# Written-out programs in a new order for a Perceiver block, with the context split before its transpose

## The chip, the cores and the metric

The kernel runs on one core of a Trainium2 chip. The core's engines work side by side, each through a program of its own in that program's order: TensorE (PE, matrix products and transposes, results in PSUM), VectorE (DVE), ScalarE (ACT), GpSimd (POOL, which reads and writes SBUF) and SyncE (SP, here the issuer of nearly all transfers). They meet at semaphores. The metric is the device time of the core in microseconds, the median of several runs; lower is better.

## The reference

32 sequences of 32 rows of 256 channels (x) read a context of 257 rows of 192 channels each. Three parts follow one another, each on the layer norm of the result so far.

```python
x = x + xattn(layernorm(x), ctx, mask)    # 16 heads of 16, keys and values from ctx
x = x + attn(layernorm(x), ...)           # retention with decay, gate, and a gelu branch beside it
x = x + ffn(layernorm(x), ...)            # 256 -> 1024 -> 256, weights made ternary

def xattn(x, context, mask):
    q, k, v = x @ Wq, context @ Wk, context @ Wv           # split into 16 heads
    attn = softmax(where(mask, q k^T * hd**-0.5, -max))    # 32 x 257 for each head
    return (attn @ v) @ Wo
def attn(x, ...):
    x_ = x / max(norm(x) * C**-0.5, 1e-8) * rms_w
    q, k, v, ff = split(x_ @ w_qkvff.T)                    # q, k rotated by position
    y = groupnorm(((q k^T) * hd**-0.5 * decay) @ v) * gn_w + gn_b
    return x + gelu(ff) @ w_ff.T + (silu(x @ w_gated.T + b_gated) * y) @ w_proj.T + b_proj
def ffn(x, ...):
    return gelu(x @ ternary(W1).T + b1) @ ternary(W2).T + b2
```

## The kernel before

**Tiling.** The 32 sequences form eight tiles of four (T = 8, TB = 4), 128 rows each. Batch n = 4t + b is sequence b of tile t.

**A batch's chain.** SP loads the 256 x 192 context of a batch in two transfers (load_context, L351): all 192 channels, and the last 64 once more, to fill a second block of 128. `context_transposed` (L459) turns them on PE in float32: four 128x128 transposes into the PSUM tile p_ct. `context_high` (ACT, L850) copies p_ct to half precision (c_hi), `context_low` (DVE, L1040) takes the remainders (c_lo, and one half of c_hi). `keys` (L470) and `values` (L487) are ten f16 products each into one PSUM tile p_kv, each followed by a high copy on ACT and a low part on DVE (k_hi, k_lo, v_s). `scores` (L499, two head groups at a time) goes to p_s, `mask_scores` (DVE) masks and takes the row maximum, `exps` (ACT) the exponentials into prob; `probs_transposed` (L513) turns them on PE into p_pt, ACT and DVE split them into p_hi and p_lo, `attend` (L527) multiplies by the values into p_o, `output_taken` (DVE) takes the result, `output_scaled` (POOL) scales it. `queries`, `last_key` and `last_value` are small POOL steps. The 257th context row is treated apart.

**A tile's chain.** All these stages go through the two banks of one PSUM tile, r0 and r1 (p_r in the rows): OT and WO (attention output; DVE adds the residual to x1 and takes statistics), norm and rms norm (DVE and POOL in turns, with a sum of squares on ACT), TR (L613, transpose), QK, GA, VR, FFN (projections), T2 (L676), ST (L685), Y (L698) for the retention, `y_rstd_` (POOL), YT (L716), ACCff (L708) and ACC (L722) for its output, then T3 (L568), Ha, Hb (L601, L608) and O2 (L655) for the last part. The number after a stage is the tile it works on.

**What sets the order.** Every engine walks steps t = 0 to 10. A step has 20 slots, five for each batch, and in each slot stand the batch's parts by a fixed rule and the tile's stages by tables (PE_PLAN, ACT_PLAN, DVE_PLAN, POOL_PLAN): a stage is written as (slot, lag), so step t has OT of tile t-1 in slot 8 and ST of tile t-2 in slot 4. Preparing the weights (weights, ternary) is spread over steps 0 and 1. Steps 0 to 2 and 7 to 10 are written out, steps 3 to 6 are a loop on every engine, whose waits compare with values computed in registers. Since every engine runs in order, a wait holds back all that stands behind it.

Of the kernel before, what the change touches and what calls it, by code (L numbers as in the profile page):

```python
# [43 lines left out]
G, A = 4, 4  # L44
# [14 lines left out]
PASSED = {}  # L59
# [26 lines left out]


JOBS = {0: {3 + i: ("qkvff", i) for i in range(6)} | {9: ("gated", 0), 12: ("means", 0)},
        1: {0: ("w1", 0), 1: ("w1", 1), 2: ("w2", 0), 3: ("w2", 1), 4: ("wff", 0), 10: ("proj", 0)}}
ORDER = [(step, slot) for step in JOBS for slot in JOBS[step]]  # L90
JOB_COUNT = {place: number for number, place in enumerate(ORDER)}
TERNARY = {13: (0, 0), 14: (0, 1), 16: (1, 0), 17: (1, 1)}
FIRST_STEP = {15: "XT", 16: "Q"}


def job_of(t, slot, inside):

    if not inside and (t, slot) in JOB_COUNT:
# [1537 lines left out]
```

## Time and profile before

| | us |
|---|---|
| device time, median of 3 runs | 430.41 (429.18 to 430.82) |
| the profiled execution's own time | 430.6 |
| its span, first to last instruction | 428.8 |
| PE busy | 345.6 (81%) |
| DVE busy | 307.8 (72%) |
| ACT busy | 230.7 (54%) |
| POOL busy | 214.6 (50%) |
| PE weight loads (beside the products) | 270.2 (63%) |

The busy time of PE includes the drain of each product, which overlaps the next one. No engine is full over the span, but PE stands at 8 to 9 tenths in most slices; the last seven slices are emptier on all engines. DMA is busy in the first 60 us (weights) and nearly idle later. Times in the views count from the start of the span.

### The profile page before, as it was taken

The page shows a single profiled execution, that of the slowest core. Times are in us where ns is not written, and L with a number is a line of the kernel's source. Part 1 is how long each engine was busy: PE and PEld are TensorE (multiplying, and loading weights), DVE is VectorE, ACT ScalarE, POOL GpSimd, SP SyncE. Part 2 cuts the span into 40 slices and gives each one's busy share as a digit, 9 for nine tenths or more (in the row PEclk, how much of TensorE's full clock was granted, in tenths as well). Part 3 has the DMA queues.
Part 4 walks back from the last instruction along what each step waited for, and adds up shares of the span by engine and source line. Part 5 has one row for each costly group of instructions (what it writes and reads, how often), then busy time and mean ns, then how long its engine had stood idle before and what let it go on. Part 6 is the DMA issues. An engine that isn't in the chain of part 4 may idle for free.

```text
span 428.8 us, 12436 instructions
## 1 busy us (share of the span) xinstructions
PE 345.6 (81%) x4084; PEld 270.2 (63%) x4084; DVE 307.8 (72%) x918; ACT 230.7 (54%) x602; POOL 214.6 (50%) x366
## 2 busy tenths in 40 slices
PE   2988779878898889898989898989898887575545
PEld 1656557656676777676767676867676666354424
DVE  2347997887889698969896988698969894543421
ACT  2248747548554955495558555855586558013102
POOL 2040393446275637564755475556554546336432
PEclk9969889989899999999999999999999999679967
DMA  6297491112111211121112111211100000000000
GB/s 175 71 316 177 101 207 35 33 32 57 33 32 33 57 33 34 44 57 31 31 43 55 31 31 43 55 31 31 43 19 15 14 2 2 14 0 2 15 0 13
DMA packets 41734, 21.90 MB, mean 51 GB/s; under 512 B 21376, under 2 KB 40800, under 8 KB 41696
## 3 DMA queue, kind: packets, MB, share of 16 engines
q1 hardware_dynamic: 41392, 21.15, 19.3%
q8 instruction: 21, 0.34, 0.3%
q10 hardware_dynamic: 304, 0.26, 0.2%
q14 instruction: 17, 0.14, 0.1%
HBM read 20.30 MB, written 1.10 MB: 50 GB/s over the span
## 4 chain that ended last, share of the span: by engine, by line
PE 31%; DVE 20%; issue 19%; ACT 18%; POOL 9%; DMA 1%; DVEq 1%; ACTq 1%; POOLq 1%; SPq 0%
ACT w_n L907 4%; DVE o_raw L1091 3%; ACT prob L871 3%; DVE k_lo L1037 3%; ACT p_hi L847 3%; ACT L871 2%; PE p_kv L492 2%; PE p_pt L523 2%; POOL qbd_hi L1431 2%; DVE p_lo L1037 1%; PE p_r L704 1%; POOL qbd_lo L1431 1%; PE p_r L628 1%; DVE st L1209 1%; PE p_r L714 1%
## 5 line engine op out<-in xcount | busy, mean ns | idle before, releaser
L871 ACT ACTIVATE prob<-sm,neg_max 128x257 f32<-128x257 f32 x128 | 63.8, 506 | 0.1
L1037 DVE SCALAR_TENSOR_TENSOR p_lo<-p_pt,p_hi 128x512 f16<-128x512 f32 x64 | 44.0, 688 | 22.0 <-ACT p_hi L847 21.6
L847 ACT ACTIVATE p_hi<-p_pt 128x512 f16<-128x512 f32 x64 | 38.1, 595 | 35.4 <-PE p_pt L523 35.3
L1069 DVE CUSTOM_DVE_ANT_0 sm<-p_s,mask_b 128x257 f32<-128x257 f32 x128 | 48.9, 420 | 0.8 <-PE p_s L510 0.5
L523 PE MATMUL p_pt<-ident,prob 128*128 128x128 f32 x256 | 39.7, 278 | 1.4 <-DVE p_lo L1037 1.1
L847 ACT ACTIVATE v_s<-p_kv 128x512 f16<-128x512 f32 x32 | 19.3, 602 | 27.9 <-PE p_kv L496 27.9
L540 PE MATMUL p_o<-v_s,p_hi 128*128 128x64 f16 x256 | 30.5, 197 | 1.4 <-DVE p_lo L1037 1.2
L523 PEld LDWEIGHTS p_pt<-ident,prob 128*128 128x128 f32 x256 | 28.7, 142 | 3.7 <-issue 2.1
L541 PE MATMUL p_o<-v_s,p_hi 128*128 128x64 f16 x256 | 30.2, 196 | 0.0
L542 PE MATMUL p_o<-v_s,p_lo 128*128 128x64 f16 x256 | 30.2, 196 | 0.0
L1415 POOL TENSOR_TENSOR o_sum<-o_raw,last_pv 128x128 f32<-128x128 f32 x16 | 7.3, 455 | 45.5 <-DVE o_raw L1091 36.0
L1091 DVE COPY o_raw<-p_o 32x64 f32<-32x64 f32 x128 | 27.1, 212 | 3.0
L540 PEld LDWEIGHTS p_o<-v_s,p_hi 128*128 128x128 f16 x256 | 23.7, 100 | 8.8 <-issue 7.6
L1037 DVE SCALAR_TENSOR_TENSOR v_s<-p_kv,v_s 128x512 f16<-128x512 f32 x32 | 21.9, 685 | 9.4 <-ACT v_s L847 9.4
L492 PE MATMUL p_kv<-wkv_hi,c_hi 128*128 128x256 f16 x64 | 19.0, 297 | 10.9 <-DVE k_lo L1037 10.7
L1451 POOL TENSOR_TENSOR w_t<-w_n,w_t 128x512 f16<-128x512 f32 x16 | 18.5, 1154 | 18.2 <-DVE w_t L1158 18.2
L1037 DVE SCALAR_TENSOR_TENSOR k_lo<-p_kv,k_hi 128x512 f16<-128x512 f32 x32 | 22.2, 694 | 4.2 <-ACT k_hi L847 3.4
L871 ACT ACTIVATION_READ_ACCUMULATOR prob<-sm,neg_max 128x1 f32 x128 | 25.1, 196 | 0.0
L847 ACT ACTIVATE k_hi<-p_kv 128x512 f16<-128x512 f32 x32 | 19.1, 597 | 10.8 <-PE p_kv L484 10.7
L541 PEld LDWEIGHTS p_o<-v_s,p_hi 128*128 128x128 f16 x256 | 23.8, 100 | 0.5
L542 PEld LDWEIGHTS p_o<-v_s,p_lo 128*128 128x128 f16 x256 | 23.7, 100 | 0.0
L1514 POOL TENSOR_TENSOR y_rstd<-y_ve,halves 128x16 f32<-128x16 f32 x8 | 23.3, 2918 | 0.7
(222 smaller groups left out, 1212.0 us busy)
## 6 DMA issues: line engine op xcount, KB each, us to landing
ctx_s<-in_ctx SPq DMA_DIRECT2D x32, 192.0 KB, 2.8
mask_b<-mask_dram SPq DMA_DIRECT2D x32, 64.2 KB, 3.1
ctx_s<-in_ctx SPq DMA_DIRECT2D x32, 64.0 KB, 2.8
w_n<-in_w SPq DMA_DIRECT2D x2, 1024.0 KB, 9.2
qkvff_n<-in_qkvff SPq DMA_DIRECT2D x1, 1280.0 KB, 6.2
xq<-in_x SPq DMA_DIRECT2D x8, 128.0 KB, 2.8
xr<-in_x SPq DMA_DIRECT2D x8, 128.0 KB, 3.0
out<-y_out SPq DMA_DIRECT2D x8, 128.0 KB, 2.7
```

Source lines behind the costliest of these rows:

```text
L492: mm(o, c_hi[:, par, j, :], wkv_hi[:, 2, :], start=True, stop=False)
L523: last = nc.tensor.transpose(p_pt[:, at:at + P], prob[:, par, 2 * pair + i, P * j:P * j + P], ident[:, :])
L540: mm(o, p_hi[:, pair, 2 * i + j, :], v_s[:, b, j, g, 0, :], start=(j == 0), stop=False)
L541: mm(o, p_hi[:, pair, 2 * i + j, :], v_s[:, b, j, g, 1, :], start=False, stop=False)
L542: last = mm(o, p_lo[:, pair, 2 * i + j, :], v_s[:, b, j, g, 0, :], start=False, stop=(j == 1))
L847: return nc.scalar.activation(o, i, ACT.Copy, scale=scale)
L871: nc.scalar.activation(prob[:, par, g, :], sm[:, g, :], ACT.Exp, bias=neg_max[:, g:g + 1], scale=-1.0, accum_out=sums[:, b, g:g + 1]).then ...
L1037: return v.scalar_tensor_tensor(out=o, in0=x, scalar=scale, in1=high, op0=ALU.mult, op1=ALU.subtract)
L1069: v.tensor_tensor_reduce(sm[:, g, :], p_s[half][:, 0:M], mask_b[:, b, :], -(HD ** -0.5), HUGE, ALU.add, ALU.min, neg_max[:, g:g + 1]).then ...
L1091: v.tensor_copy(o_raw[rows, par, :, :], own).then_inc(sem("o_taken"), 1)
L1451: g_.tensor_tensor(h_lo[:, part, :], h_g[:, part, :], h_hi[:, part, :], ALU.subtract).then_inc(sem("h_lo_ready"), 1)
L1514: g_.tensor_tensor(y_rstd[:, :], y_ve[:, :], halves[:, 0, :], ALU.pow).then_inc(sem("y_rstd_ready"), 1)
```

## The change

**Order.** The slots and tables are gone. Every engine has a list of one step's stages, written out by hand (`run(stage, t - lag, ...)`), and a dictionary `moved` that takes stages of the first steps and the last ones out of the list and puts them behind another. PE, DVE, ACT and POOL walk steps from -1, so what was start-up code is part of the lists. There is no loop any more, no value in a register and no `PASSED` semaphore. A few waits that the order had given are written out (OT waits for `st_ready`, XT and TR for the weights' jobs, GA for x_hi and x_lo). SP keeps its order.

**Context.** A batch is loaded once, 192 channels. `context_high` (ACT) makes the f16 copy from SBUF as the rows arrive, `context_low` moves from DVE to POOL and writes the remainders beside it (c_16, 384 columns a row); PE turns these six 128x128 blocks in f16, and a new ACT step, `context_taken`, copies the 768 columns to SBUF (c_t). The key and value weights get six blocks instead of four, and the products stay ten of 256 columns for keys and ten for values. `prob` and `wkv32` share memory, so the first `exps` waits until the weights' source is no longer read; f_xn, x2b and y_out lie in qkvff_n.

```diff
+def runner(moved, started):
+    away = {item for items in moved.values() for item in items} | set(started)
+    def play(item):
+        stage, *where = item
+        stage(*where)
+        for other in moved.get(item, []):
+            play(other)
+    def run(stage, u, *where):
+        if 0 <= u < T and (stage, u, *where) not in away:
+            play((stage, u, *where))
+    return run
...
-                sp.dma_start(ctx_s[:, b, :, 0:CC], src).then_inc(sem(f"ctx_in{b}"), 16)
-                sp.dma_start(ctx_s[:, b, :, CC:], src[:, :, P:CC]).then_inc(sem(f"ctx_in{b}"), 16)
+                sp.dma_start(ctx_s[:, b, :, :], d["ctx"][n, 0:MF, :].rearrange("(j p) c -> p j c", p=P)
+                             ).then_inc(sem(f"ctx_in{b}"), 16)
...
             def context_transposed(t, b):
-                need(pe, sem("hi_done"), n)
-                need(pe, sem("lo_done"), 2 * n)
-                for j in range(2):
-                    nc.tensor.transpose(p_ct[:, P * j:P * j + P], ctx_s[:, b, j, 0:P], ident[:, :])
-                for j in range(2):
-                    last = nc.tensor.transpose(p_ct[:, 256 + P * j:256 + P * j + P], ctx_s[:, b, j, P:], ident[:, :])
+                pe.wait_ge(sem("hi_done"), n + 1)
+                pe.wait_ge(sem("lo_done"), n + 1)
+                need(pe, sem("ct_ready"), n)
                 for j in range(2):
+                    for k in range(3):
+                        at = 384 * j + P * k
+                        last = nc.tensor.transpose(p_ct16[:, at:at + P], c_16[:, par, j, P * k:P * k + P], ident16[:, :])
...
             def context_high(t, b):
+                act.wait_ge(sem(f"ctx_in{b}"), 16 * (t + 1))
+                copy(c_16[:, par, :, 0:CC], ctx_s[:, b, :, :]).then_inc(sem("hi_done"), 1)
+            def context_taken(t, b):
                 act.wait_ge(sem("ct_done"), n + 1)
                 need(act, sem("v_done"), n - 1)
+                copy(c_t[:, par, :, :, :].rearrange("p j k n -> p (j k n)"), p_ct16[:, 0:768]
+                     ).then_inc(sem("ct_ready"), 1)
...
-                v.tensor_tensor(c_lo[:, par, :, :], p_ct[:, 0:256].rearrange("p (j n) -> p j n", j=2),
-                                c_hi[:, par, 0:2, :], ALU.subtract).then_inc(sem("lo_done"), 1)
-                v.tensor_tensor(c_hi[64:P, par, 2:4, :], p_ct[64:P, 256:512].rearrange("p (j n) -> p j n", j=2),
-                                c_hi[64:P, par, 2:4, :], ALU.subtract).then_inc(sem("lo_done"), 1)
...
+            def context_low(t, b):
+                n, par = 4 * t + b, b % 2
+                pool.wait_ge(sem("hi_done"), n + 1)
+                g_.tensor_tensor(c_16[:, par, :, CC:], ctx_s[:, b, :, :], c_16[:, par, :, 0:CC], ALU.subtract
+                                 ).then_inc(sem("lo_done"), 1)
```

The order on PE between ACC of tile t-2 and TR of tile t-1 in the middle of a step (p_ct is the context's tile, p_kv that of keys and values, p_s the scores; `x2` stands for two instructions). Before:

```order
1083 L725 MATMUL p_r<-wproj,y_t 128x256 x2
1084 L135 REGISTER_ALU
1085 L508 MATMUL p_s<-k_hi,qbd_hi 128x257
1086 L509 MATMUL p_s<-k_lo,qbd_hi 128x257
1087 L510 MATMUL p_s<-k_hi,qbd_lo 128x257
1088 L135 REGISTER_ALU
1089 L508 MATMUL p_s<-k_hi,qbd_hi 128x257
1090 L509 MATMUL p_s<-k_lo,qbd_hi 128x257
1091 L510 MATMUL p_s<-k_hi,qbd_lo 128x257
1092 L620 MATMUL p_r<-ident,xn 128x128 x2
1093 L622 MATMUL p_r<-ident,xu 128x128 x2
```

The same engine and place now (L700 is ACC, L441 to L445 are keys, L429 the context's transposes), up to the six scores rows 1038 to 1043, behind which TR stands in row 1044:

```order
1026 L700 MATMUL p_r<-wproj,y_t 128x256 x2
1027 L441 MATMUL p_kv<-c_t,wkv_hi 128x256
1028 L442 MATMUL p_kv<-c_t,wkv_lo 128x256
1029 L443 MATMUL p_kv<-c_t,wkv_hi 128x256
1030 L444 MATMUL p_kv<-c_t,wkv_lo 128x256
1031 L445 MATMUL p_kv<-c_t,wkv_hi 128x256
1032 L441 MATMUL p_kv<-c_t,wkv_hi 128x256
1033 L442 MATMUL p_kv<-c_t,wkv_lo 128x256
1034 L443 MATMUL p_kv<-c_t,wkv_hi 128x256
1035 L444 MATMUL p_kv<-c_t,wkv_lo 128x256
1036 L445 MATMUL p_kv<-c_t,wkv_hi 128x256
1037 L429 MATMUL p_ct<-ident,c 128x128 x6
```

Between ACC and TR stood six products; now ten of keys and six transposes stand there as well.

POOL between the retention's variance and the layer norm of the next tile. Before:

```order
161 L1512 TENSOR_SCALAR y_ve<-y_ss 128x16
162 L1514 TENSOR_TENSOR y_rstd<-y_ve,halves 128x16
163 L135 REGISTER_ALU
164 L1431 TENSOR_TENSOR qbd_hi<-q_hi,head_mask 128x2x128
165 L1431 TENSOR_TENSOR qbd_lo<-q_lo,head_mask 128x2x128
166 L135 ISA
167 L1431 TENSOR_TENSOR qbd_hi<-q_hi,head_mask 128x2x128
168 L1431 TENSOR_TENSOR qbd_lo<-q_lo,head_mask 128x2x128
169 L1389 TENSOR_SCALAR var_eps<-mv 128x1
170 L1391 TENSOR_TENSOR rstd<-var_eps,halves 128x1
171 L1444 TENSOR_TENSOR nrm<-sum_sq,halves 128x1
```

And now (L1583 is context_low):

```order
199 L1710 TENSOR_SCALAR y_ve<-y_ss 128x16
200 L1712 TENSOR_TENSOR y_rstd<-y_ve,halves 128x16
201 L1583 TENSOR_TENSOR c<-ctx_s,c 128x2x192
202 L1575 TENSOR_SCALAR var_eps<-mv 128x1
203 L1577 TENSOR_TENSOR rstd<-var_eps,halves 128x1
204 L1601 TENSOR_TENSOR last_pv<-vl,prob_raw 128x64
205 L1642 TENSOR_TENSOR nrm<-sum_sq,halves 128x1
206 L1591 COPY k_hi<-kl_hi 128x2
```

The queries no longer stand between y_rstd and the norm's root; one context_low does.

PE behind the last attention, with the tiles 6 and 7. Before (OT 7, WO 7, ACCff 6, YT 6, ACC 6, TR 7):

```order
1653 L551 MATMUL p_r<-ident,o_c 64x64 x8
1654 L565 MATMUL p_r<-wo,o_t 128x256 x2
1655 L714 MATMUL p_r<-wff,ff_g 128x256 x4
1656 L551 MATMUL p_r<-ident,y_n 64x64 x8
1657 L725 MATMUL p_r<-wproj,y_t 128x256 x2
1658 L620 MATMUL p_r<-ident,xn 128x128 x2
```

And now:

```order
2622 L512 MATMUL p_r<-ident,o_c 64x64 x8
2623 L530 MATMUL p_r<-wo,o_t 128x256 x2
2624 L512 MATMUL p_r<-ident,y_n 64x64 x8
2625 L689 MATMUL p_r<-wff,ff_g 128x256 x4
2626 L700 MATMUL p_r<-wproj,y_t 128x256 x2
2627 L594 MATMUL p_r<-ident,xn 128x128 x2
```

YT stands ahead of ACCff now; the rest of this stretch keeps its order on PE.

## Rows read from the trace of the kernel before

**Rows 1.** Windows: start:end, length, busy us (count) PE PEld DVE ACT POOL, clock, DMA.

```profile
0.00:22.30 22.30, 12.33 (x52) 8.59 (x52) 7.01 (x19) 5.50 (x9) 3.92 (x15) 1.00 0.45 120
22.30:62.40 40.10, 30.82 (x264) 23.15 (x264) 31.11 (x89) 25.06 (x66) 17.09 (x29) 0.85 0.80 200
62.40:101.60 39.20, 34.69 (x402) 27.67 (x400) 31.15 (x97) 24.43 (x66) 18.36 (x41) 0.93 0.17 43
101.60:145.30 43.70, 38.58 (x486) 30.47 (x484) 35.39 (x108) 27.03 (x71) 24.46 (x44) 0.96 0.17 44
...
189.00:232.50 43.50, 38.67 (x504) 31.04 (x504) 36.24 (x110) 27.26 (x73) 25.44 (x45) 1.00 0.16 40
...
319.40:369.60 50.20, 41.16 (x559) 31.72 (x558) 38.88 (x115) 29.96 (x79) 25.24 (x38) 0.98 0.03 10
369.60:428.80 59.20, 33.45 (x328) 24.52 (x328) 19.58 (x53) 9.84 (x27) 23.86 (x27) 0.78 0.02 6
```

**Rows 2.** PE's waits from 163.3 to 206.8 us: total us, times, longest.

```profile
PE p_r L620 <- DVE x L1256: 1.4, 1, 1.4
PE p_r L704 <- DVE st L1209: 1.0, 1, 1.0
PE p_r L661 <- DVE scratch L1176: 0.9, 1, 0.9
PE p_r L628 <- DVE f_lo L1133: 0.8, 1, 0.8
```

**Rows 3.** Groups by line, the context's steps: busy us, mean ns.

```profile
L847 ACT ACTIVATE c_hi<-p_ct 128x512 f16<-128x512 f32 x32 | 19.3, 604 | 7.7 <-PE p_ct L467 7.6
L1046 DVE TENSOR_TENSOR c_hi<-p_ct,c_hi 64x256 f16<-64x256 f32 x32 | 13.7, 428 | 1.0
L1044 DVE TENSOR_TENSOR c_lo<-p_ct,c_hi 128x256 f16<-128x256 f32 x32 | 13.4, 418 | 8.5 <-ACT c_hi L847 8.4
```

**Rows 4.** Chain of work, the context's transposes: start us, length us.

```profile
240.92 0.22 PE p_ct L465 x2
241.14 0.23 PE p_ct L467 x2
```

**Rows 5.** Timeline of PE: start us, length us.

```profile
66.94 0.62 PE L769 MATMUL p_r<-ident,w_t 128*128 128x128 f16 x8
67.40 0.61 PE L523 MATMUL p_pt<-ident,prob 128*128 128x128 f32 x4
```

**Rows 6.** Groups by line, bounds for the new ACT and POOL steps.

```profile
L1451 POOL TENSOR_TENSOR w_t<-w_n,w_t 128x512 f16<-128x512 f32 x16 | 18.5, 1154 | 18.2 <-DVE w_t L1158 18.2
L1474 POOL TENSOR_TENSOR x_res<-x,xn 128x256 f32<-128x256 f32 x8 | 6.2, 779 | 0.0
L920 ACT ACTIVATE squares<-xn 128x256 f32<-128x256 f32 x8 | 3.3, 418 | 27.9 <-DVE xn L1140 27.9
```

**Rows 7.** Timeline of the first 24 us.

```profile
8.18 1.23 DVE L1037 SCALAR_TENSOR_TENSOR wkv_lo<-wkv,wkv_hi 128x1024 f16<-128x1024 f32 x1
11.64 0.47 PE L797 MATMUL p_r<-last_t,wkv 128*128 128x32 f32 x2
15.71 0.69 PE L582 MATMUL p_r<-ident,xnq 128*128 128x128 f32 x2
18.32 1.74 PE L589 MATMUL p_r<-xq_t,wq 128*128 128x128 f32 x8
```

**Rows 8.** Chain of work behind the last attention.

```profile
377.69 3.41 PE p_r L714 x8
381.11 0.86 PE p_r L551 x16
```

**Rows 9.** Timeline of PE where the loop goes back.

```profile
188.85 0.22 PE L598 MATMUL p_r<-f_lo,w 128*128 128x128 f16 x1
189.00 0.29 PE L508 MATMUL p_s<-k_hi,qbd_hi 64*128 64x257 f16 x2
```

**Rows 10.** One line of DVE: ns min/median/max.

```profile
L1233 DVE TENSOR_TENSOR y_n<-y_ctr,y_rstd x8: 393/469/887, 123.8 to 409.9; 128x256 f32<-128x256 f32 x8
```

More of the change, by code:

```diff
@@ L88 @@
[L88 to L98, printed above, removed]
-        return JOB_COUNT[t, slot], *JOBS[t][slot]
-    return None
@@ L103, in placed @@
-def placed(t, b, later, inside):
-    tile, place = t + (b + later) // TB, (b + later) % TB
-    return (tile, place) if inside or 0 <= tile < T else None
-def due(plan, slot, t, inside):
-    first = not inside and t == 0
-    if first and FIRST_STEP.get(slot) in [name for stages in plan.values() for name, _ in stages]:
-        yield FIRST_STEP[slot], 1
-    for name, lag in plan.get(slot, []):
-        if first and name in FIRST_STEP.values():
-            continue
-        if inside or 0 <= t - lag < T:
-            yield name, t - lag
@@ L121, in run_steps @@
-def run_steps(engine, step):
-    for t in range(3):
-        step(t)
-    with engine.Fori(3, T - 1) as t:
-        step(t, True)
-    for t in range(T - 1, T + 3):
+def runner(moved, started):
[9 more added lines that the diff above has]
+    return run
@@ L128, in run_steps @@
+def run_steps(engine, step):
+    for t in range(T + 3):
         step(t)
 def need(engine, semaphore, value):
-    if isinstance(value, int) and value <= 0:
-        return
-    engine.wait_ge(semaphore, value)
+    if value > 0:
+        engine.wait_ge(semaphore, value)
 def apart(engine, *waits):
-    waits = [w for w in waits if not (isinstance(w[1], int) and w[1] <= 0)]
     for semaphore, value in waits:
-        engine.wait_ge(semaphore, value)
-    if any(not isinstance(value, int) for _, value in waits):
-        engine.sem_inc(PASSED[engine], 1)
+        need(engine, semaphore, value)
@@ L603, in Ha @@
                 pe.wait_ge(sem("f_lo_ready"), u + 1)
-                if not (isinstance(u, int) and u + 1 == T):
+                if not (u + 1 == T):
                     pe.wait_ge(sem("vr_ready"), u + 2)
@@ L608, in Hb @@
             def Hb(u):
-                if not (isinstance(u, int) and u + 1 == T):
+                if not (u + 1 == T):
                     pe.wait_ge(sem("ff_g_ready"), u + 2)
@@ L655, in O2 @@
             def O2(u):
-                if not (isinstance(u, int) and u + 1 == T):
+                if not (u + 1 == T):
                     pe.wait_ge(sem("qk_t_ready"), u + 2)
@@ L716, in YT @@
             def YT(u):
[L718 removed]
+                more = u + 1 < T
                 apart(pe, (sem("y_n_ready"), u + 1), (sem("x1_ready"), u + 2 if more else 0))
@@ L844, in _ @@
+            for t in range(-1, T + 3):
+                step(t)
         @blk.scalar
@@ L1030, in _ @@
+            for t in range(-1, T + 2):
+                step(t)
         @blk.vector
         def _(dve):
-            PASSED[dve] = sem("dve_passed")
             v = nc.vector
@@ L1381, in _ @@
+            for t in range(-1, T + 3):
+                step(t)
         @blk.gpsimd
         def _(pool):
-            PASSED[pool] = sem("pool_passed")
             g_ = nc.gpsimd
@@ L1585, in tables @@
+            for t in range(-1, T + 2):
+                step(t)
 def tables():
```

754 lines of the change are left out of this document (488 added, 266 removed).

## The prediction

> **What bounds the kernel now.** I read the busy times by stretch first [rows 1]. The first scores of tiles 0, 1 and 2 start at 22.3, 62.4 and 101.6 us; from then on a tile takes 43.4 to 43.7 us, in the written-out step 2 as in the looped ones (the row from 189.0 stands for four of them, tiles 3 to 6). Tile 7 takes 50.2 us up to the end of the last attention, and a tail of 59.2 us follows. In a steady tile PE is busy for 38.67 of 43.5 us, DVE for 36.24, ACT 27.3, POOL 25.4. So PE stands first and DVE close behind, but neither is full: PE lacks 4.8 us in each tile. The list of PE's waits in one tile [rows 2] says what it waits for. The four longest, 1.4, 1.0, 0.9 and 0.8 us, are all in p_r, in the tile's chain: TR for the sum and norm ahead of it, Y for DVE's decayed scores, O2 for DVE's copy behind T2, a projection for f_lo. None of them is a lack of an engine. The next stage of one tile's chain stands on PE too soon behind the last one, and what it waits for is elsewhere in a queue. In the steady tiles the order is thus worth up to 4.8 us a tile, and beneath it lies what the engines must do.
>
> **The context's path, part by part.** *DVE* loses context_low, 0.418 + 0.428 us a batch [rows 3], 3.4 us a tile: 36.2 becomes 32.8. *PE*: four float32 transposes start 0.11 us apart (two in 0.22, then two in 0.23 [rows 4]), 0.45 us a batch. Eight f16 ones start at 66.94 and what follows them at 67.40 [rows 5], 0.0575 each; six are 0.35. That gives 0.10 a batch, 0.4 a tile, 3.2 in all. *ACT*: c_hi's 0.604 us [rows 3] goes. The new copy has 384 columns, between 0.418 for 256 [rows 6] and 0.604 for 512: 0.50. context_taken has 768 columns, between 0.604 and, in proportion, 0.91: 0.82, since 256 columns more cost about 0.2 there. Together +0.72 a batch, 2.9 a tile: ACT at 30.2. *POOL*: 384 columns lie between 0.779 for 256 and 1.154 for 512 [rows 6]: 0.95, +3.8 a tile, POOL at 29.2. All of ACT's and POOL's addition lies beneath PE's 38.3 as long as the order keeps a batch's copy, remainder and transposes apart; if that cover is gone, the price is a wait on PE up to four times a tile. The loads lose the repeated 64 channels, while key and value weights grow by half; neither is on the path after the start.
>
> What POOL does can also slow DVE, where both read SBUF. y_n takes 0.393 us at best, 0.469 in the median and 0.887 once [rows 10]. With 3.8 us more of POOL a tile against 25.4 this grows by a seventh; even if y_n always took 0.89 it would be 0.4 us a tile, on an engine with 5 us to spare. I set 0. The Trainium skill (GPSIMD Engine Reference, section Specifications) says that POOL shares its SBUF interfaces with VectorE and that they contend where DVE reads two SBUF inputs. By that rule DVE's two-input steps on SBUF would all stretch, and the tile would still be PE's.
>
> **The steady tiles.** PE busy 38.67 - 0.4 = 38.3 is what is left if no wait is. I then walked the lists of all four engines through one step, adding up durations, to see whether a product's input is ready when PE comes to it. TR now stands behind ten key products and six transposes more, about 1.4 us; on DVE and POOL the queries (four products of POOL, 0.6 us each) no longer stand ahead of the norm's root. Y has seven groups ahead of it where it had two; YT comes some 8 us of PE work behind Y, against y_rstd's path; T3 comes 9 us behind ACC. In this walk DVE ends each step 2 to 4 us ahead of PE, and the four waits of [rows 2] are gone or below 0.5. POOL is the tightest: its o_c for OT, the root y_rstd and the context's remainder each come within 1 us of need. I keep 0.4 us of the 4.8, and so take 38.7 us a tile. Bounds: 37.5, if drains counted as busy are filled as well, and 41.3, if half of the waits stay. Five tiles (2 to 6) were 217.8 us (101.6 to 319.4) and become 193.5.
>
> **The start.** Up to the first scores PE now needs the f16 parts. POOL takes the mask first and then the remainder, done near 9.1; wkv_low grows from 1.23 [rows 7] to 1.85 and now stands ahead of last_taken, which so ends near 10.4. The float32 products for the last rows take 4.1 us as before (11.64 to 15.71), XT 0.6, Q 1.7 [rows 7], keys 2.1 and their two copies 1.3; with the hops the first scores come at 20.7 instead of 22.3. Bounds 19.7 and 22.3.
>
> **Tiles 0 and 1.** In both DVE has 31.1 us of work [rows 1] and PE 30.8 and 34.7, within 40.1 and 39.2 us, with the weights' work among it. DVE's relief is 3.4 us a tile, and the waits are of the kind above. I take 37.0 and 36.5; bounds 35 each, and 40 and 38.
>
> **Tile 7.** PE is busy for 41.2 of 50.2 us and DVE for 38.9 [rows 1]. Nothing new comes in behind it, so its scores and transposes stand apart and wait for each other. The new lists pull TR, QK, GA and VR of tile 6 and T3 and FFN between its batches. Adding up the products from its first scores to its last attention gives 37.5 us, and DVE's steps about as much. I take 44.0; bounds 42 and 48.
>
> **The tail** keeps its order on PE but for YT ahead of ACCff. ACCff took 3.41 us at half clock, then YT 0.86 and two DVE steps of 0.43 before ACC [rows 8]; now YT and those run ahead of it and beside it. That is 1.7 us: 59.2 becomes 57.5, bounds 56 and 59.2. Everything else there is a chain of single steps that the change leaves.
>
> **The sum.** 20.7 + 37.0 + 36.5 + 193.5 + 44.0 + 57.5 = 389.2 us. The profiled execution has 1.8 us around its span (430.6 against 428.8) and stands 0.2 from the median: 391 us, 9% less than now.
>
> **The rivals.**
> *Half of the waits stay.* The lists fix an order that only fits if every step has the length it was laid out for; a single late POOL result moves all behind it. Then the five tiles take 41.3 us, tile 0 and 1 39 each, tile 7 46: 13 + 4.5 + 2 more, 411 us. For it: POOL within 1 us of need at three places. Against: the walk, and DVE's lower load.
> *PE stands at the context's transposes, and it gets slower.* Each waits for POOL's remainder, which stands in POOL's queue behind waits for q_mv, mv and f_mv from DVE. POOL would be late four times a tile. The gain is some 39 us over about seven tiles, 5.6 a tile, so it decides from 1.4 us for each of the four; at 2 us it is 56 us, 447 us. Against: two of the four remainders in each tile are made a whole batch or more ahead of use, and POOL has 9 us a tile free.
> *The order changes nothing*, because PE's 38.67 in truth hides DVE's limit and new waits replace the old: only PE's 3.2 us and the tail's 1.7 go, 425 to 431 us.
> *The loop was the cost.* At the way back the last product of one pass and the first of the next start 0.15 us apart [rows 9], and looped tiles take no longer than the written-out tile 2. So I give writing out nothing; if a pass did lose something it cannot exceed its 4.8 us of PE idle, three ways back, 14 us: 377. The Trainium skill (Runtime: NRT & Kernel Launch, section Instruction fetch mechanics) says that a taken branch outside the fetched pages stalls the engine, and that unrolled code avoids it. By that rule there would be such a gain; the trace does not show it on PE.
>
> **How the numbers follow.** Forecast, 377 to 402 us: 0.66. Half of the waits, 402 to 420: 0.20. Slower, above 432: 0.06. No change: 0.05, of which 0.03 lie within 0.5% and 0.02 just below. The loop's gain, below 380: 0.03. The low bounds add up to 19.7 + 70 + 187.5 + 42 + 56 + 1.8 = 377; the high ones to 22.3 + 78 + 206.5 + 48 + 59.2 + 1.8 = 416. Some 8 in 10 lie between 377 and 412. A difference of 0.5% is about what the measurement can tell from none: faster 0.91, same 0.03, slower 0.06.
>
> **What would show it.** The distance of first scores between tiles 3 and 6 is 38.7 us with PE busy for at least 38; DVE is busy for 33 of it and POOL for 29. PE's waits for DVE in p_r fall below 1 us a tile in sum. If instead PE waits at context_transposed for context_low, the second rival holds; if DVE's or POOL's waits move to p_lo and v_s with PE's idle above 3 us, the first. The f16 copy should take 0.5, context_taken 0.8, context_low 0.95 us. The first scores come near 20.7, the tail lasts 57 to 58 us. The forecast is wrong if a tile takes over 41.3 us, or if a step of the walk is much longer than I took it, context_low on POOL before all.

## The result and the profile after

| | before | after |
|---|---|---|
| time, median (lowest to highest) | 429.8 us (428.8 to 430.8), 4 runs | 390.6 us (389.4 to 390.9), 4 runs |
| ratio, 95% interval | | 0.908 (0.906 to 0.910) |
| span of the profiled execution | 428.8 us | 388.6 us |
| granted clock over the span | 0.944 | 0.939 |

The 391 us that were forecast are met, but by terms that miss in both directions. The busy times of the changed kernel by stretch, as in [rows 1], are these (each engine's busy us, the granted clock, DMA share, GB/s). A stretch ends where the first scores of the next tile start. The row from 170.1 is tile 4; those of tiles 5 and 6 read like it (38.2 and 38.1 us).

```profile
core 0: us, PE busy (x) PEld busy (x) DVE busy (x) ACT busy (x) POOL busy (x), PEclk, DMA share, GB/s
0.00:22.40 22.40, 9.76 (x40) 6.56 (x41) 5.58 (x14) 6.41 (x10) 7.78 (x17) 1.00 0.44 121
22.40:64.95 42.55, 32.44 (x284) 24.28 (x285) 30.56 (x82) 28.13 (x71) 22.41 (x32) 0.88 0.76 193
64.95:95.10 30.15, 29.37 (x371) 24.08 (x372) 27.05 (x88) 25.46 (x67) 15.91 (x36) 1.00 0.11 29
95.10:131.80 36.70, 36.54 (x507) 30.54 (x506) 32.27 (x102) 30.38 (x73) 28.52 (x52) 1.00 0.16 42
131.80:170.10 38.30, 37.65 (x512) 31.17 (x512) 34.12 (x102) 29.81 (x77) 29.02 (x49) 1.00 0.14 40
170.10:208.30 38.20, 37.56 (x511) 31.10 (x512) 34.09 (x102) 29.77 (x77) 28.92 (x49) 1.00 0.15 42
284.60:328.60 44.00, 41.18 (x591) 32.83 (x590) 38.58 (x111) 31.45 (x84) 30.58 (x44) 1.00 0.04 12
328.60:388.60 60.00, 37.77 (x330) 27.06 (x328) 19.88 (x53) 9.74 (x27) 25.54 (x30) 0.69 0.02 5
```

| part | before | forecast (bounds) | after |
|---|---|---|---|
| start to first scores | 22.3 | 20.7 (19.7 to 22.3) | 22.4 |
| tile 0 | 40.1 | 37.0 (35 to 40) | 42.55 |
| tile 1 | 39.2 | 36.5 (35 to 38) | 30.15 |
| tiles 2 to 6 | 217.8 | 193.5 (187.5 to 206.5) | 189.5 |
| tile 7 | 50.2 | 44.0 (42 to 48) | 44.0 |
| tail | 59.2 | 57.5 (56 to 59.2) | 60.0 |
| sum | 428.8 | 389.2 | 388.6 |

In a steady tile PE is now busy for 37.6 of 38.2 us. Its list of waits there has two entries left. Of the four of [rows 2] only Y's, for st, is among them:

```profile
engine line waited for: us in total, times, longest us
PE p_r L679 <- DVE st L1316: 0.4, 1, 0.4
PE p_kv L453 <- DVE k_lo L1153: 0.2, 1, 0.2
```

The new steps of the context's path cost what was taken for them, 0.81, 0.51 and 0.96 us in the mean. Their groups, two of ACT and one of POOL (line, engine, operation, out<-in, shape, count | busy us, mean ns | idle before):

```profile
L891 ACT ACTIVATE c_t<-p_ct 128x768 f16<-128x768 f16 x32 | 25.8, 806 | 3.1 <-PE p_ct L429 3.1
L891 ACT ACTIVATE c<-ctx_s 128x384 f16<-128x384 f32 x32 | 16.5, 514 | 3.4 <-PE p_ct L429 1.9 <-DMA ctx_s<-in_ctx 1.0 <-PE p_r L729 0.5
L1583 POOL TENSOR_TENSOR c<-ctx_s,c 128x384 f16<-128x384 f32 x32 | 30.6, 956 | 5.6 <-ACT c L891 5.5
```

### The profile page after: what moved, and what is told of

It reads as the page before. It is cut to its first block, busy times and chain, and to the rows that moved or that the text cites. A ratio compares the mean times of both kernels' runs of the same rounds, so it can differ in the third digit from the quotient of the medians.

```text
span 388.6 us, 11726 instructions
## 1 busy us (share of the span) xinstructions
PE 337.3 (87%) x4148; PEld 269.9 (69%) x4148; DVE 290.6 (75%) x854; ACT 250.7 (65%) x634; POOL 246.6 (63%) x398
## 4 chain that ended last, share of the span: by engine, by line
PE 58%; DVE 16%; issue 10%; ACT 7%; POOL 6%; SPq 1%; DMA 1%; DVEq 0%; POOLq 0%; ACTq 0%
PE p_pt L484 6%; PE p_r L689 3%; PE p_r L512 3%; PE p_s L469 3%; ACT w_n L961 2%; PE p_ct L429 2%; PE p_r L700 2%; PE p_r L530 2%; DVE sm L1176 2%; PE p_r L569 2%; DVE v_s L1153 2%; DVE p_lo L1153 2%; PE p_kv L441 2%; PE p_r L570 2%; POOL y_rstd L1712 2%
## 5 line engine op out<-in xcount | busy, mean ns | idle before, releaser
L925 ACT ACTIVATE prob_raw<-sm,neg_max 128x257 f32<-128x257 f32 x128 | 64.2, 504 | 5.7 <-DVE neg_max L1176 5.5
L1176 DVE CUSTOM_DVE_ANT_0 sm<-p_s,mask_b 128x257 f32<-128x257 f32 x128 | 50.3, 418 | 10.4 <-PE p_s L471 9.3
L484 PE MATMUL p_pt<-ident,prob_raw 128*128 128x128 f32 x256 | 41.0, 283 | 5.3 <-DVE p_lo L1153 3.5
L484 PEld LDWEIGHTS p_pt<-ident,prob_raw 128*128 128x128 f32 x256 | 28.0, 142 | 13.5 <-ACT prob_raw L925 7.2
L1583 POOL TENSOR_TENSOR c<-ctx_s,c 128x384 f16<-128x384 f32 x32 | 30.6, 956 | 5.6 <-ACT c L891 5.5
L501 PE MATMUL p_o<-v_s,p_hi 128*128 128x64 f16 x256 | 29.4, 194 | 1.0 <-DVE p_lo L1153 0.9
L502 PE MATMUL p_o<-v_s,p_hi 128*128 128x64 f16 x256 | 29.4, 194 | 0.0
L503 PE MATMUL p_o<-v_s,p_lo 128*128 128x64 f16 x256 | 29.4, 194 | 0.0
L891 ACT ACTIVATE c_t<-p_ct 128x768 f16<-128x768 f16 x32 | 25.8, 806 | 3.1 <-PE p_ct L429 3.1
L925 ACT ACTIVATION_READ_ACCUMULATOR prob_raw<-sm,neg_max 128x1 f32 x128 | 24.7, 193 | 0.0
```

The source lines that it names most:

```text
L484: last = nc.tensor.transpose(p_pt[:, at:at + P], prob[:, par, 2 * pair + i, P * j:P * j + P], ident[:, :])
L501: mm(o, p_hi[:, pair, 2 * i + j, :], v_s[:, b, j, g, 0, :], start=(j == 0), stop=False)
L502: mm(o, p_hi[:, pair, 2 * i + j, :], v_s[:, b, j, g, 1, :], start=False, stop=False)
L503: last = mm(o, p_lo[:, pair, 2 * i + j, :], v_s[:, b, j, g, 0, :], start=False, stop=(j == 1))
L891: return nc.scalar.activation(o, i, ACT.Copy, scale=scale)
L925: nc.scalar.activation(prob[:, par, g, :], sm[:, g, :], ACT.Exp, bias=neg_max[:, g:g + 1], scale=-1.0, accum_out=sums[:, b, g:g + 1]).then ...
```

## Experiments

The change has three parts: the loop, the context's path, the order. The first five kernels take them apart. All times are medians. A ratio is to the kernel before as it ran beside that experiment (428.4 to 429.7 us). Lengths of single tiles and waits come from one profiled execution of each kernel.

**The loop alone** (`u1_loop_out`), from the kernel before:

```diff
-    for t in range(3):
-        step(t)
-    with engine.Fori(3, T - 1) as t:
-        step(t, True)
-    for t in range(T - 1, T + 3):
+    for t in range(T + 3):
         step(t)
```

> The kernel before with its loop over tiles 3 to 6 written out, and nothing else. If the loop costs nothing, as the forecast has it, the time stays within 1.5 us of 429.8 and tiles 3 to 6 take 43.4 to 43.7 us each. If fetching or the way back cost something, each of the four tiles gets shorter, by up to its 4.8 us in which PE is idle, and the time falls to between 415 and 425 us.

Measured: 425.2 us, ratio 0.994 (0.989 to 0.9985), just above the 415 to 425 expected of a loop that costs something. A steady tile takes 42.8 us instead of 43.5, and the core executes 11607 instructions instead of 12436. The four waits of [rows 2] are 1.2, 0.8, 0.8 and 0.6 us here; in the kernel before they are 1.4, 1.0, 0.9 and 0.8 in the first looped tile and 1.2, 1.0, 0.9 and 0.8 in the others. So the loop did cost about 0.7 us in each of its four tiles. Neither reading that spoke against it ahead of the runs was a measure of it. Without the loop the same two products start just as far apart as the 0.15 us of [rows 9], so the cost lies inside the pass, not at the way back:

```profile
185.26 0.22 PE L594 MATMUL p_r<-f_lo,w 128*128 128x128 f16 x1
185.41 0.29 PE L504 MATMUL p_s<-k_hi,qbd_hi 64*128 64x257 f16 x2
```

And the written-out tile 2, with which the looped tiles were compared, took its 43.7 us at a granted clock of 0.96, the looped ones theirs at 1.00. Here it runs at 1.00 too and takes 42.5:

```profile
100.10:142.60 42.50, 37.00 (x489) 29.34 (x487) 35.30 (x108) 27.00 (x71) 24.53 (x45) 1.00 0.18 48
```

That the instructions which the loop needs for waits against a register are what lengthens the waits fits the count, but was not tried by itself.

**The order alone** (`u3_order_alone`): the changed kernel with the old path. On PE, ACT and DVE:

```diff
-                nc.tensor.transpose(p_ct16[:, at:at + P], c_16[:, par, j, P * k:P * k + P], ident16[:, :])
+                nc.tensor.transpose(p_ct[:, P * j:P * j + P], ctx_s[:, b, j, 0:P], ident[:, :])
...
-                copy(c_16[:, par, :, 0:CC], ctx_s[:, b, :, :]).then_inc(sem("hi_done"), 1)
+                copy(c_hi[:, par, :, :], p_ct[:, :].rearrange("p (j n) -> p j n", j=4)).then_inc(sem("hi_done"), 1)
...
                 run(ST, t - 2)
+                run(context_low, t, 2)
```

> The changed kernel with the old context path: four float32 transposes, ACT's copy of p_ct, DVE's two subtractions, four weight blocks; the order and the written-out loop stay. Theory 1, the order makes the gain: a tile takes PE's 38.6 us plus 0.5 to 1 us of waits, 39.1 to 39.6, which gives 394 to 398 us. Theory 2, the new order needs DVE's relief, since DVE has 37.5 us to do in each tile: PE waits 2 us and more a tile, 405 us or more.

Measured: 404.8 us, ratio 0.947 (0.944 to 0.951), a steady tile of 40.45 us. That is Theory 2's time (404.8 where 405 or more was expected). PE is idle for 1.9 us of the tile, in many short waits: the longest is 0.6 us, for o_c. The first scores start at 19.3 us here, 3.1 us sooner than in the changed kernel.

**The context's path alone** (`u2_context_alone`), from the kernel with its loop written out. The first try had the copy and the remainder three batches ahead:

```diff
+                    if part == 1 and next3:
+                        context_high(*next3)
...
                     if part == 4 and next2:
-                        context_high(*next2)
+                        context_taken(*next2)
...
+                    if part == 3 and next3:
+                        context_low(*next3)
```

> The kernel before with its loop written out and only the context's path changed: ACT's copy and POOL's remainder stand three batches ahead of the scores, ACT takes the transposes where it made the copy before, the plans of all stages stay. Theory 1, the order makes the waits: only PE's 0.4 us a tile and what its idle 4.8 us lose by DVE's relief go, so a tile stays above 42 us and the time at 420 to 427 us. Theory 2, DVE's load makes the waits, and 3.4 us less on DVE shorten them alone: a tile takes 39.5 to 41 us, the time is 400 to 410 us. Theory 3, POOL's 3.8 us more a tile come late four times: above 431 us.

Measured: 441.7 us, ratio 1.032 (1.026 to 1.037), slower than before, in the range of Theory 3. But Theory 3's reason is not what the trace shows. The steady tile is 43.1 us, and PE's list there has no wait at the context's transposes. The loss is in tile 0 (47.7 us) and in single tiles behind it. ACT stood 8.0 us at a copy whose context had not arrived. Two more kernels moved the early copies, first `u4_context_late_loads` (the same list of places for the remainder on POOL):

```diff
-                    if part == 1 and next3:
-                        context_high(*next3)
+                    ahead = ([] if t == 0 and b == 0 else [next2] if t == 0 and b < 3 else
+                             [next2, next3] if t == 0 else [next3])
+                    if part == 1:
+                        for place in ahead:
```

> u2_context_alone with the copies and remainders of the first three batches of tile 1 one batch later, so that ACT no longer stands 8.0 us at a copy whose context is still on its way. If that wait is what made context alone slower, tile 0 falls from 47.7 to 40 to 41 us and tiles 1 and 2 to 38 and 43, and the time to 424 to 429 us, about that of the kernel with only its loop written out (425.2). If POOL's place in the old plans is at fault, it stays above 435 us.

Measured: 442.2 us, 1.025 (1.016 to 1.033), again above 435. Tile 0 still took 48.7 us; I had moved the wrong copies. ACT's timeline shows which one it is:

```profile
55.80 0.51 ACT L846 ACTIVATE c<-ctx_s 128x384 f16<-128x384 f32 x1
64.06 0.52 ACT L846 ACTIVATE c<-ctx_s 128x384 f16<-128x384 f32 x1 [7.75 <-DMA ctx_s<-in_ctx]
64.49 0.58 ACT L846 ACTIVATE p_hi<-p_pt 128x512 f16<-128x512 f32 x1
```

It is the third context of tile 1, whose load SP issues behind all weights, at 59.9 us. Behind the copy stand the probabilities that tile 0 needs. `u5_context_at_need` moves that one too:

```diff
-                    ahead = ([] if t == 0 and b == 0 else [next2] if t == 0 and b < 3 else
-                             [next2, next3] if t == 0 else [next3])
+                    ahead = ([] if t == 0 and b == 0 else [next2] if t == 0 or (t == 1 and b < 2) else
+                             [next2, next3] if t == 1 and b == 2 else [next3])
```

> As u4_context_late_loads, and the copies of batches 2 and 3 of tile 1, whose loads SP issues behind all weights (near 58 us), also stand one batch later: in u4 ACT stood 7.7 us at the first of them, with probabilities queued behind it. If that place alone made context alone slower, tile 0 now takes 40 to 42 us instead of 48.7, and the time falls to 425 to 432 us, no faster than the kernel with only the loop written out (425.2), since its steady tiles took 43.1 against 42.8. If it stays above 435 us, the context's path is at odds with the old plans in other places too.

Measured: 434.6 us, 1.013 (1.009 to 1.017), between the two expected ranges. Tile 0 is back at 40.6 us. The profiled execution is the fastest of its four (431.5). What is left in it against the loop alone: the start is 24.4 instead of 21.6 us, since PE's first context transposes, now at 11.06, and the keys behind them stand ahead of the last rows' products there, and wait for POOL's remainder behind the mask; a steady tile takes 43.1 instead of 42.8; and two tiles took 44.3 at a clock of 0.96, for which I have no cause. So the path, put into the old plans at these places, makes nothing faster. Other places in the old plans were not tried.

The steady tiles side by side, one tile each, with the columns of [rows 1]. First the loop alone, then the path alone (`u5_context_at_need`), then the order alone; the last two have the loop written out as well:

```profile
185.40:228.20 42.80, 38.74 (x502) 30.88 (x500) 36.64 (x110) 27.29 (x73) 25.38 (x45) 1.00 0.15 40
```

```profile
188.30:231.40 43.10, 38.46 (x510) 30.57 (x508) 33.86 (x102) 29.47 (x77) 28.77 (x49) 1.00 0.13 36
```

```profile
177.60:218.00 40.40, 38.51 (x501) 31.12 (x500) 36.77 (x110) 27.47 (x72) 25.27 (x45) 1.00 0.17 44
```

Under the old plans DVE is busy for 2.8 us less and the tile takes 0.3 us more. Under the new order the same path takes the tile from 40.4 to 38.2. The two parts are worth more together (4.6 us a tile beyond the loop) than one by one (2.4 and -0.3).

**Where the path's 2.2 us come from.** `d3_low_on_dve` keeps the f16 path but gives the remainder to DVE:

```diff
-                pool.wait_ge(sem("hi_done"), n + 1)
-                g_.tensor_tensor(c_16[:, par, :, CC:], ctx_s[:, b, :, :], c_16[:, par, :, 0:CC], ALU.subtract
+                dve.wait_ge(sem("hi_done"), n + 1)
+                v.tensor_tensor(c_16[:, par, :, CC:], ctx_s[:, b, :, :], c_16[:, par, :, 0:CC], ALU.subtract
```

> The changed kernel with the context's remainder on DVE in place of POOL, still from SBUF into c_16: four operations of 0.42 to 0.55 us a tile, so DVE is busy for 35.8 to 36.3 of 38.2 us and POOL for 25.2. If DVE's load is what the context's path relieves, a tile takes 39.5 to 40.5 us as in the kernel with the order alone (40.45): 397 to 402 us. If PE's fewer and shorter transposes are what counts, a tile stays at 38.2 to 38.6 us: 388 to 393 us, with a start some 2 us shorter in either case, since the first remainder no longer takes 2.26 us.

Measured: 400.1 us, 0.933 (0.927 to 0.939). The time is in the range of DVE's load; the tile, 39.1 us, lies between the two. `d2_pool_twice` loads POOL:

```diff
+                if n > 3:
+                    need(pool, sem("spare_done"), n - 4)
+                    g_.tensor_tensor(spare[:, :, :], ctx_s[:, b, :, :], c_16[:, par, :, 0:CC], ALU.subtract
+                                     ).then_inc(sem("spare_done"), 1)
```

> The changed kernel with each context remainder of tiles 1 to 7 computed twice on POOL, first into a spare tile that nobody reads and then as before: 3.7 us more a tile, POOL busy for 32.7 of 38.2 us. If POOL's remainder, roots and o_c are close to need, as the walk ahead of the forecast had it (within 1 us at three places), each is now 0.9 us later and PE stands 1 to 3 us more a tile: 397 to 410 us. Rival: the lists leave more room than that, 391 to 393 us.

Measured: 394.8 us, 0.919 (0.917 to 0.922), between the two expected ranges. Its profiled execution is the slowest of its five (398.4 us), with 46.5 us in tile 0. A steady tile of d3, then of d2:

```profile
178.80:217.90 39.10, 37.76 (x511) 31.05 (x512) 35.34 (x106) 30.02 (x77) 26.00 (x45) 1.00 0.15 40
```

```profile
176.90:215.90 39.00, 37.89 (x510) 30.87 (x510) 34.60 (x102) 29.63 (x77) 32.72 (x53) 1.00 0.16 39
```

From the order alone to d3 the tile gets 1.3 us shorter, with DVE busy for 1.4 us less (36.8 to 35.3) and PE for 0.75 less. That step can't be divided: PE's transposes are shorter, DVE has less to do, and p_ct is now freed by ACT's copy where it was freed by DVE's subtractions. From d3 to the changed kernel the tile gets another 0.9 us shorter, with 1.25 us less on DVE (34.1), PE's work the same and POOL busy for 2.9 us more. So an us taken off DVE is worth about 0.7 us of the tile here, though DVE is never full.

Against the changed kernel (30.15 us) d3 takes 4.7 us more in tile 1 (34.8), and the order alone 4.2 more (34.3). POOL has little room too: 3.8 us more of it cost 0.8 us a tile, just below the expected 1 to 3. It need not be that POOL's results came late. PE's list in d2's tile has two waits, both for DVE (0.6 us at p_lo, 0.4 at st), and DVE itself is busy for 0.5 us more (34.6), beside a busier POOL.

**Does distance matter?** `d1_tr_close` puts TR back behind ACC on PE:

```diff
                 run(ACC, t - 2)
+                run(TR, t - 1)
                 run(keys, t, 3)
...
                 run(scores, t, 2, 3)
-                run(TR, t - 1)
```

> The changed kernel with TR on PE back right behind ACC for tiles 1 to 5; its distance of a set of key products, six context transposes and two scores is gone. In the changed kernel's trace xu is there 0.97 us after ACC ends. If distance is what the order is worth, PE waits about 1.0 us more at TR in each of five tiles, 5 us in all: 395 to 396 us. Rival: PE's lost time is won back, because what follows TR then finds its inputs ready; then below 1.5 us more, 391 to 392 us.

Measured: 398.2 us, 0.929 (0.927 to 0.931), 7.6 us more than the changed kernel, where 5 were expected. A steady tile takes 39.9 us, 1.7 more, and its list of PE's waits has the old wait again:

```profile
PE p_r L594 <- DVE x L1363: 1.5, 1, 1.5
PE p_r L679 <- DVE st L1316: 0.4, 1, 0.4
```

Nothing is won back. The wait is even longer than the 0.97 us read off. I take the reason to be that what PE does later comes later to DVE, which then has xu later; no run separates that.

**The start.** `e1_head`:

```diff
-            mask_values()
             context_low(0, 0)
+            mask_values()
...
-            wkv_low()
             last_taken()
+            wkv_low()
```

> The changed kernel with two swaps at its start: POOL makes the first context remainder ahead of the mask, and DVE takes the last rows' transposes ahead of wkv_low. If the remainder's 2.26 us beside wkv_low and the wait behind it are what held the start at 22.4 us, the last rows' products start near 8.5 to 9.5 instead of 11.65, the first scores come at 19.5 to 20.5 us, and the time is 388 to 389 us. If the queries' path (xq, its root on POOL, xnq at 11.96) is next, only 0.5 to 1 us is won: 389.5 to 390 us.

Measured: 386.8 us, 0.901 (0.899 to 0.903), better than both ranges. The first scores start at 19.3 us, the last rows' products at 7.95. In the changed kernel this stood there (start, us, engine, operation):

```profile
8.40 1.80 DVE L1153 SCALAR_TENSOR_TENSOR wkv_lo<-prob_raw,wkv_hi 128x1536 f16<-128x1536 f32 x1 [5.18 <-ACT wkv_hi L891]
8.70 2.26 POOL L1583 TENSOR_TENSOR c<-ctx_s,c 128x384 f16<-128x384 f32 x1
10.12 0.18 DVE L1433 COPY last_t<-p_r 128x32 f32<-128x32 f32 x1
```

The remainder behind the mask took 2.26 us beside wkv_lo and ended at 10.96; PE's context transposes and the products behind them waited for it, to 11.65. Ahead of the mask, from 4.99, it takes 0.91. d3 shows the two causes apart: with the remainder early (on DVE) and last_taken still behind wkv_low, the products started at 10.64 and the first scores at 21.7. So the late remainder cost about 0.7 us of the start, and last_taken's place some 2.4 beneath it.

**The tail.** `e2_tail_swap` changes PE's list by one entry:

```diff
+                (WO, 7): [(ACCff, 6)],
                 (Y, 7): [(ACCff, 7)],
```

> The changed kernel with ACCff of tile 6 back ahead of YT of tile 6, behind WO of tile 7, as it stood in the tail of the kernel before. In the changed kernel's chain YT waits until 335.72 for y_n, which stands on DVE behind WO's sum and statistics, and ACCff's 3.71 us follow it. With the swap undone ACCff runs from 334.24 to 337.95, YT and DVE's two steps to 339.8, ACC starts near 339.8 instead of 340.55: 0.7 us less, a tail of 59.3 us and 389.9 us. By the forecast's term the order YT, ACCff was worth 1.7 us, so undoing it would cost 1.7: 392.3 us.

Measured: 388.1 us, 0.905 (0.901 to 0.909), 2.5 us less than the changed kernel and better than both expected times. From the last attention to the end of the span it takes 55.9 us instead of 60.0. The changed kernel's PE, then that of e2, then that of d3, whose tail has the changed kernel's order:

```profile
335.72 1.12 PE L512 MATMUL p_r<-ident,y_n 128*64 128x64 f32 x16 [1.52 <-DVE y_n L1340]
336.77 3.78 PE L689 MATMUL p_r<-wff,ff_g 128*128 128x256 f32 x8
340.34 1.56 PE L700 MATMUL p_r<-wproj,y_t 128*128 128x256 f32 x4
```

```profile
335.49 2.46 PE L689 MATMUL p_r<-wff,ff_g 128*128 128x256 f32 x8
337.88 0.69 PE L512 MATMUL p_r<-ident,y_n 128*64 128x64 f32 x16
```

```profile
349.05 1.12 PE L512 MATMUL p_r<-ident,y_n 128*64 128x64 f32 x16 [1.63 <-DVE y_n L1346]
350.09 3.12 PE L689 MATMUL p_r<-wff,ff_g 128*128 128x256 f32 x8
```

The order is only part of the 4.1 us. Up to the end of ACC the tail takes 10.5 us in e2 and 13.3 in the changed kernel. With the changed kernel's order it takes 12.1 us in d3 (clock 0.72 there) and 12.2 in the order alone (0.86, e2's being 0.84). So the swap is worth about 1.7 us at the same clock.

The rest goes with the clock. What follows ACC is the same code in all of them and takes 43.9 us in d3 (at 0.83), 45.4 in e2 (0.76) and 46.7 in the changed kernel (0.71), and d3's whole tail takes 56.0 without the swap. The idle time ahead of YT did not bring the lower clock either: in the changed kernel the lower level, 1.2 GHz, was granted from 331.2 us on, and the 1.52 us began at 334.2. Why one kernel has more of the lower level than another is open.

Tile 0, whose code is the same, took 1.3 us more here (43.9), as in d1 and f1 (43.8); in e1 and f2 it took 42.4 and 42.5 as in the changed kernel, all at a clock of 0.88 to 0.89. I don't know why, and it hides part of the gain.

**Work to hold the clock** (`f1_head_tail`): both edits above, and products that nobody reads where PE waits in the tail. There are 65 of them, by the entries of the list; the 55 of the expectation are a wrong sum.

```diff
+            def filler(count):
+                for _ in range(count):
+                    mm(p_kv[:, 0:512], ident16[:, :], k_hi[:, 0, :, 0:MF], start=True, stop=True)
...
-                (Y, 7): [(ACCff, 7)],
+                (WO, 7): [(ACCff, 6)],
+                (Y, 6): [(filler, 5)],
+                (OT, 7): [(filler, 2)],
...
+                (Y, 7): [(filler, 4), (ACCff, 7), (filler, 9)],
+                (YT, 7): [(filler, 4)],
+                (ACC, 7): [(filler, 9)],
```

> The changed kernel with the two swaps of e1_head, the one of e2_tail_swap, and 55 products of 512 columns in the tail whose result nobody reads, placed where PE waits, so that it is busy there. The tail took 60.0 us at a granted clock of 0.69 of full speed, 57.6 at 0.78 in u3_order_alone and 56.0 at 0.81 in d3_low_on_dve. If the clock is what the tail hangs on and work raises it, the granted clock there comes above 0.9, ACCff takes 2.0 instead of 3.7 us, the last products of O2 0.11 apart instead of 0.21, and the tail 54 to 56.5 us: 381 to 384 us. Rival: the filling products themselves stand in the way or change nothing, and the tail stays at 59 us or more: 386 us or more.

Measured: 379.8 us, 0.885 (0.882 to 0.887), better than expected. The tail of e2, then that of f1:

```profile
330.20:386.10 55.90, 33.90 (x328) 24.42 (x328) 19.77 (x53) 9.72 (x27) 25.29 (x30) 0.77 0.02 6
```

```profile
327.10:378.80 51.70, 40.11 (x393) 24.64 (x393) 20.27 (x53) 9.61 (x27) 25.25 (x30) 0.99 0.02 6
```

The count of PE's products is 65 higher, and the tail is 4.2 us shorter, with the clock at its upper level, 2.4 GHz, nearly throughout (0.99): ACCff takes 1.89 us.

**POOL beside DVE** (`f2_gate_later`), from f1:

```diff
-                run(gate_out, t - 2)
...
                 run(values_low, t, 1)
+                run(gate_out, t - 2)
```

> f1_head_tail with one DVE step moved: gate_out stands behind values_low of batch 1 instead of ahead of probs_low of the tile before, some 2 us later, so that POOL's v_blocks (1.89 us, two inputs in SBUF) no longer runs beside it. gate took 1.29 us in the median there, against 0.42 in the kernel before. If POOL beside it is what stretches gate, it takes 0.42 to 0.6 us, and DVE is busy for 33.2 instead of 34.1 us a tile. The steady tile (38.2 us, PE busy 37.6) has at most 0.6 us to give: by the 0.8 us for each us of DVE's load that the kernels with the remainder on DVE and with the order alone show, it would use all of that up, 37.6 us and a time of 376 to 378 us. Rival: PE bounds the tile now, DVE's shorter step is not seen, 379.5 to 380.5 us.

Measured: 378.3 us (376.8 to 382.3), 0.882 (0.878 to 0.885), between the first theory's 376 to 378 and the rival's 379.5. A steady tile takes 37.72 us instead of 38.2, and DVE is busy for 33.3. These are gate's eight executions in f1 and then in f2 (shortest/median/longest ns), and f2's tile:

```profile
L1320 DVE SCALAR_TENSOR_TENSOR gate<-gate_th,gate_b x8: 411/1288/1857, 113.7 to 353.4; 128x256 f32<-128x256 f32 x8
```

```profile
L1320 DVE SCALAR_TENSOR_TENSOR gate<-gate_th,gate_b x8: 411/414/795, 111.5 to 349.5; 128x256 f32<-128x256 f32 x8
```

```profile
165.95:203.67 37.72, 37.40 (x511) 31.09 (x509) 33.30 (x102) 29.78 (x77) 28.85 (x49) 1.00 0.16 43
```

Against f1 that is 1.5 us less in the medians, with intervals that overlap, so the times alone do not show a gain. The tiles of the profiles say it more clearly: tiles 3 to 6 are each 0.48 us shorter, for 0.8 us less on DVE, which is 0.6 for an us. (The 0.8 that the expectation starts from puts the whole step from the order alone to the changed kernel, 2.2 us for 2.7, down to DVE, the shorter transposes included.) The time is 12% below the kernel before and 3% below the changed one.

## Why the forecast was right, and where it was not

- **The bound.** Right for PE: it was first, and its waits in the tile's chain were what an order could give back. But not the order alone gave them back. Of the 5.3 us that a steady tile lost (43.5 to 38.2), the loop gives 0.7, the order 2.4, and the path 2.2, the last only in the new order.
- **The steady tiles**, 38.7 forecast, 38.2 measured. The walk was right that the four waits go. It sized PE's floor at 38.3 busy, where it is 37.6 and so below the "at least 38" that was to show it: with the new path PE's busy time is 0.95 us lower than with the order alone (38.51), not the 0.4 that I took from the starts of the transposes [rows 4, 5]. The upper bound of 41.3 is called half of the waits, but half of 4.8 us above 38.3 is 40.7.
- **The context's path as a PE saving of 3.2 us in all.** This term was mis-sized by its kind: under the new order the path is worth 12 to 14 us (spans of 401.1 and 388.6, medians of 404.8 and 390.6), of which 9.5 come when the remainder leaves DVE for POOL (400.1 to 390.6). I counted DVE's relief as spare room because DVE was below PE. An us off DVE was worth 0.6 to 0.7. That the tile's chain passes through DVE again and again is my reading of it; no run tests that. The walk had part of this gain in it, since it was made with the new path's durations, and so the total does not miss by it.
- **"I give writing out nothing."** As a price this is wrong by 3 us, at 0.7 us a tile. The total is not off by it, since the walk gives back all of PE's idle 4.8 us but 0.4, whatever made them. For the same reason the rival's 377 us take the same idle time off twice. The two readings behind the zero, 0.15 us at the way back and the length of tile 2, were measures of something else, as `u1_loop_out` shows: the distance is 0.15 without a loop too, and tile 2 ran at 0.96 of the clock.
- **DVE beside POOL, "I set 0".** A miss in size. DVE's busy time came out at 34.1 us a tile, not 33, most of it in gate, 1.29 us for 0.42. I priced y_n [rows 10] and not the operation that the new order puts beside v_blocks. f2 shows 0.48 us a tile for it. Over the kernel gate's eight executions take 5.1 us more than before, y_n's only 0.8 more, though their median rose from 0.469 to 0.848 us.
- **The start**, 20.7 forecast, 22.4 measured. The step that failed is "done near 9.1": the remainder began at 8.70, took 2.26 us and held the products at 11.65. My other term, last_taken behind wkv_low, was right at 10.1 to 10.4. Neither delay had to be: the order alone, which has none of the two, starts at 19.3, and e1 gives the 3 us back.
- **Tiles 0 and 1**, 73.5 forecast, 72.7 measured, but 42.55 and 30.15, both outside their bounds. The boundary has moved, by the order: with the order alone the two take 44.6 and 34.3 us, with the loop alone 40.3 and 38.3, and the changed kernel has 20 products more in tile 0 and 31 fewer in tile 1 than the kernel before. The sum held. From the order alone to the changed kernel it falls by 6.2 us, so most of it is the path's.
- **Tile 7.** Right, 44.0.
- **The tail**, 57.5 forecast, 60.0 measured. "YT and those run ahead of it" failed: y_n stands on DVE behind WO's sum and statistics until 335.7, and PE idles 1.5 us, so the swap costs about 1.7 us where it was to win 1.7. "A chain of single steps that the change leaves" failed too: DVE now takes the last batch's output ahead of the retention's sums, and PE's OT starts 2.2 us behind the last attention where it started 4.4 behind. And the clock was taken as it was: 0.78 became 0.69.
- **The rivals.** That PE stands at the context's transposes did not occur in the steady tiles, not even with POOL's remainder doubled (39.0 us). The old path in the new order keeps 1.9 us of idle PE a tile (404.8 us), so half of the waits staying was near.

So the mechanism held for the steady tiles, and that the total was hit to 0.4 us is in part luck: the start and the tail came out 4.2 us too long, tiles 0 and 1 together 0.8 and tiles 2 to 6 together 4.0 too short.

## What to carry to other kernels

When one engine is full but for waits, price a change of order and the load of the engines in its chain together: here the order was worth 2.4 us a tile, the path minus 0.3, both 4.6. A step moved ahead in a queue wants its input earlier too, its load included, and what it overlaps with changes; look for both before the sum. Before a stretch serves as a measure of another, compare the granted clock of the two. And where a stretch is a chain of single steps, read its clock before crediting an edit with its length: here the same code took 43.9 to 46.7 us.

## What the runs showed of the chip

POOL and DVE hold each other up where both work in SBUF. gate took 415 to 423 ns in all eight executions before; beside POOL's v_blocks it took up to 1.86 us. In the changed kernel's timeline:

```profile
177.41 1.89 POOL L1685 TENSOR_TENSOR w_n<-vr,batch_mask 128x1024 f32<-128x1024 f32 x1
178.29 1.29 DVE L1303 SCALAR_TENSOR_TENSOR gate<-gate_th,gate_b 128x256 f32<-128x256 f32 x1
```

Moved away, it took 0.41 us again. In the other direction POOL's remainder took 2.26 instead of 0.91 us beside wkv_lo. It looks like a wait rather than a slower rate: five of gate's eight executions began while v_blocks ran, 0.3 to 0.9 us behind its start, and each ended 0.28 us behind its end (here 179.30 and 179.58); the remainder ended 0.76 us behind wkv_lo's end. The Trainium skill (GPSIMD Engine Reference, section Specifications) says that POOL's SBUF interfaces are shared with VectorE and contended where DVE has two SBUF inputs; gate and wkv_lo have two, and these runs agree. The section names a 2-port mode of VectorE as the other condition. xnq, with one large input in SBUF, took 0.99 instead of 0.41 us beside the remainder, and no run here shows which mode it is in.

The granted clock was 0.56 in the stretch from 330.8 to 342.5 of the changed kernel, a chain of single steps in which PE waits between its products, and products of no use, put where PE waits, held it at 0.99 over the whole tail, for 4.2 us net.

A loop's cost need not show at its way back. Without it there were 829 instructions fewer and a tile took 0.7 us less, and the products on either side of the way back stood 0.15 us apart in both kernels.
